# Second attention of a two-layer decoder: the weighted sums of a group of heads in one block at unit 4, instead of one portion each at units 3 to 6

### What does this kernel compute?

```python
def _L1_attn_ref(x, W_kqv, b_kqv, W_proj, b_proj, slopes):
    kqv = x @ W_kqv + b_kqv
    k, q, v = jnp.split(kqv, 3, axis=-1)
...
    attn = jnp.einsum('bqhd,bkhd->bhqk', q, k) * (1.0 / jnp.sqrt(jnp.float32(D)))
...
    bias = slopes[:, None, None] * jnp.tril(rel)
    bias = jnp.where(j > i, NEG_INF, bias)
    attn = jax.nn.softmax(attn + bias[None], axis=-1)
    y = jnp.einsum('bhqk,bkhd->bqhd', attn, v).reshape(b, s, e)
    return y @ W_proj + b_proj
...
x = x + _L1_attn_ref(_layernorm(x, axis=-1), ...)
```

### What does the change do?

`outputs` for all four portions is called at unit 4, after the unit's query score and ahead of its key score, instead of one portion at each of the units 3, 4, 5 and 6. `KEPT_AT` goes from 7 to 6: ScalarE copies `o_ps` one exponential earlier. The instructions and their operands are the same.

```diff
--- before.py
+++ after.py
@@ -2028,7 +2028,7 @@
     G = HEADS // GH
     UNITS = 3 * GH
     SCORES_AT = (1, 2, 1, 2, 1, 2, 1, 2, 0, 0, 0, 0)
-    TURN_AT, OUTPUTS_AT, KEPT_AT, TURN_OUTPUTS_AT = 9, 3, 7, 11
+    TURN_AT, OUTPUTS_AT, KEPT_AT, TURN_OUTPUTS_AT = 9, 4, 6, 11
 
 
     Q_UNITS = (((3, 0),), ((2, 0), (0, 3 * P)), ((1, 0),))
@@ -2291,8 +2291,9 @@
                             scored += 1
                         if u == TURN_AT and following[0] is not None:
                             turn_maxima(*following)
-                        if OUTPUTS_AT <= u < OUTPUTS_AT + TB and (gr or not first):
-                            outputs(*before, u - OUTPUTS_AT)
+                        if u == OUTPUTS_AT and (gr or not first):
+                            for t in range(TB):
+                                outputs(*before, t)
                         if gr == 0 and u in (0, 1, 8, 10):
                             project_v(b, (0, 1, 8, 10).index(u))
                         if gr == 1 and nxt is not None:
```

### Where does the old version spend its time?

One profiled execution on the slowest core, in us unless ns is written; L12 is line 12 of the kernel. 1 busy time (PEld: TensorE's weight loads), 2 busy tenths in 40 slices (PEclk: granted clock), 3 DMA queues, 4 the chain that ended last, 5 costly groups with the idle time before them and its releaser, 6 DMA issues. The chain is left out here.

```text
span 2602.9 us, 35946 instructions
## 1 busy us (share of the span) xinstructions
PE 2296.4 (88%) x11000; PEld 1606.9 (62%) x11001; DVE 1166.9 (45%) x3367; ACT 708.1 (27%) x1377; POOL 637.9 (25%) x804
## 2 busy tenths in 40 slices
PE   7996888639999578888888789898999999999998
PEld 4763555527777345555555467775777777777766
DVE  4553887533333356666765345543222222222234
ACT  2222554301111224444444322111122222222211
POOL 1113767653000323333322200105400000000053
PEclk9997998759999768989999889878999999999999
DMA  9910000222222232333333000153201111111033
GB/s 324 386 56 1 1 7 27 96 87 63 64 63 64 73 80 63 78 79 82 83 75 66 14 7 4 34 196 137 68 29 32 32 32 32 34 33 33 24 100 95
DMA packets 147319, 185.73 MB, mean 71 GB/s; under 512 B 21186, under 2 KB 115458, under 8 KB 146946
## 3 DMA queue, kind: packets, MB, share of 16 engines
q1 hardware_dynamic: 133298, 149.12, 19.8%
q0 software_dynamic: 12288, 33.57, 4.2%
q10 hardware_dynamic: 1616, 1.57, 0.2%
HBM read 75.68 MB, written 74.45 MB: 58 GB/s over the span
## 5 line engine op out<-in xcount | busy, mean ns | idle before, releaser
L1881 PE MATMUL e_up_ps<-e_wgu,e_xT 128*128 x1152 | 344.9, 452 | 0.0
L1987 DVE TENSOR_TENSOR e_h<-e_act_g,e_up_ps 128x344 f32<-128x344 f32 x208 | 106.6, 513 | 494.5 <-PE e_ht_ps L1888 394.5
L2420 DVE CUSTOM_DVE_ANT_0 a_s_ps<-a_s_ps,a_causal 128x512 f32<-128x512 f32 (+3 forms) x512 | 241.1, 516 | 119.7 <-PE a_s_ps L2205 111.7
L1914 ACT ACTIVATE e_act_g<-e_up_ps 128x344 f32<-128x344 f32 x208 | 95.2, 458 | 697.4 <-DVE e_h L1987 394.3
L1881 PEld LDWEIGHTS e_up_ps<-e_wgu,e_xT 128*128 128x128 f32 x1152 | 218.9, 190 | 103.7
L2344 ACT ACTIVATE a_prob<-a_st_ps 128x512 f32<-128x512 f32 (+1 forms) x384 | 197.7, 523 | 300.5 <-PE a_st_ps L2222 293.2
L1836 POOL DMA_INDIRECT e_wgu<-slots_y,slot x64 | 61.2, 956 | 662.3 <-DMA slots_y<-e_y 608.6
L2205 PE MATMUL a_s_ps<-a_ks,rf_qs 68*128 68x512 f32 (+3 forms) x512 | 156.1, 373 | 60.6 <-DVE a_most L2420 47.7
L2222 PE MATMUL a_st_ps<-rf_qs,a_ks 128*128 128x512 f32 (+3 forms) x512 | 189.3, 421 | 12.3 <-DMA rf_qs<-a_m_lo 9.3
L1897 PE MATMUL e_y_ps<-e_wd,e_hT 128*128 x864 | 198.4, 379 | 0.0
L2132 POOL TENSOR_SCALAR_AFFINE_SELECT a_prob<-a_prob 128x256 f32<-128x256 f32 x256 | 101.5, 421 | 372.7 <-ACT a_prob L2344 371.4
(11 more groups left out here) (417 smaller groups left out, 3849.5 us busy)
## 6 DMA issues: line engine op xcount, KB each, us to landing
slots_x<-zero_row SPq DMA_DIRECT2D x4, 8448.0 KB, 50.3
e_xin<-slots_x SPq DMA_DIRECT2D x144, 128.0 KB, 2.0
slots_y<-e_y SPq DMA_DIRECT2D x144, 128.0 KB, 1.7
e_w<-in_L_ffn_w SPq DMA_DIRECT2D x16, 512.0 KB, 9.5
rf_qs<-a_hi SPq DMA_DIRECT2D x32, 256.0 KB, 5.1
a_ks<-a_hi SPq DMA_DIRECT2D x32, 256.0 KB, 5.4
rf_qs<-a_lo SPq DMA_DIRECT2D x32, 256.0 KB, 6.4
a_ks<-a_lo SPq DMA_DIRECT2D x32, 256.0 KB, 7.3
```

The costliest lines, as they stand in the source:

```text
L1881: last = pe.matmul(up_ps[:, 2 * half_ + u_, 0:H], xT[:, j, k * P:(k + 1) * P], up[:, k, u_, half_ * H:(half_ + 1) * H], start=k == 0, stop ...
L1914: act.activation(act_g[:, :], up_ps[:, 2 * half_, 0:H], ACT.Silu).then_inc(gated, 1)
L1987: dve.tensor_tensor(h[:, half_ * H:(half_ + 1) * H], act_g[:, :], up_ps[:, 2 * half_ + 1, 0:H], ALU.mult).then_inc(h_kept, 1)
L2420: last = dve.tensor_tensor_reduce(s_ps[:, u % 2, off:off + cols], s_ps[:, u % 2, off:off + cols], causal[:, S - cols:], 1.0, -3.0e38, ALU. ...
```

### How long did it take before?

| | us |
|---|---|
| median of 3 runs | 2592.53 (2592.06 to 2614.16) |
| the profiled execution, its own time | 2604.88 |
| its span in the profile | 2602.9 |
| PE busy in the span | 2296.4 (88%) |
| DVE busy | 1166.9 (45%) |
| ACT busy | 708.1 (27%) |
| POOL busy | 637.9 (25%) |
| `s_ps` matmuls, L2205, 512 instructions | 156.1 |
| `st_ps` matmuls, L2222, 512 instructions | 189.3 |
| `o_ps` matmuls, L2236, 1024 instructions | 105.2 |

### What happened to the run time?

New time over old: 1.0066, so slower.

| | before | after |
|---|---|---|
| median, us | 2595.07 (2581.65 to 2614.16, 6 runs) | 2618.22 (2608.34 to 2624.82, 6 runs) |
| ratio to before | 1 | 1.0066, 95% interval 1.0037 to 1.0096 |
| span of the profiled execution, us | 2602.9 | 2606.5 |

The change makes the kernel slower by 0.66% (0.37 to 0.96%), about 17 us of 2600 (10 to 25 us; the two medians alone lie 23 us apart). The forecast was 2603 us, worked out as about 10 us above the 2592.53 us known of the kernel before; the measured median lies in the stated range, 15 us above that point.

The account below looks back on a forecast made before the run. The prediction took TensorE to set the pace. Per group, 1.0 us of new waits less 0.3 us regained and 0.4 us gained gave 0.3 us; times 31, about 10 us slower: 2603 us, 8 in 10 between 2578 and 2625.

Parts of the forecast that it names:

- TensorE sets the pace: Where the portions run, TensorE is busy 5.18 of 5.20 us, so only gaps on TensorE count, once per group.
- The gain, 0.4 us a group from fewer changes between kinds of matmul: At the four portions: one block takes about 2.3 us at full clock instead of 2.70 us, saving about 0.4 us a group.
- The cost, two new waits of about 0.7 and 0.5 us behind the block, none ahead of it: Units five to seven: TensorE's query scores, with two buffers, wait for VectorE; about 1.0 us a group after subtracting 0.2 us.
- a wait of before: Between the portions of the kernel before: an existing idle time of 0.22 us, taken off the new waits as 0.2 us.
- less 0.3 us regained: In a group's last units, ScalarE's slack and projections regain part of the delay: 0.3 us a group taken off.
- From the group to the kernel: Over the 31 groups with other work around: 0.3 us a group, about 10 us slower in all.
- The rival, a backlog of VectorE that hides the waits: VectorE works off its backlog under the block, later waits don't appear, 0.4 us a group stay: about 2580 us; no chance given.

### Why was the prediction right on the direction and short on the size?

**The main cause.** Four portions of weighted sums, which stood between TensorE's query scores, now stand in one block ahead of one key score. The changed kernel is slower because behind the block nothing stands between the query scores but key scores, and TensorE, with two buffers for query scores, waits for VectorE's reductions. In the stretch of this attention its matmuls waited for them 119 times in place of 53, 82.2 us in place of 42.7. With the reductions alone made shorter (over 128 keys each) the kernels with and without the block came out at 0.9834 and 0.9843 of the kernel before, too close to tell apart, and the block's cost at full clock fell from 0.79 to 0.25 us for each group of four heads.

**TensorE sets the pace.** The prediction counted gaps on TensorE alone, since it was busy for 5.18 of 5.20 us while the portions ran. That was right: the change adds no instruction, and the account closes on TensorE. In a group of 15.69 us before and 16.43 us after, idle time rose from 1.42 to 2.81 us and busy time fell from 14.27 to 13.62 us.

**The gain, 0.4 us a group from fewer changes between kinds of matmul.** The block itself took 2.29 us where the four portions took 2.70, 0.41 us less, as forecast. The forecast's way there had some luck: it took the last group's block, 4.05 us at a mean granted clock of 0.59, as if all of it had run at half the full clock (2.03 us), and added 0.27 us for edges; 4.05 x 0.59 gives 2.39 us, and in the changed kernel the block's matmuls show 2.36 us. But the matmuls' busy time fell by 0.65 us a group in all. The other 0.24 us came from neighbours: the key score of unit 6, behind one of the new waits, takes 0.40 us where it took 0.50 us. The cause of that part was not isolated. The Trainium skill, "TensorE: Matmul & The Clock Gate", section "Architectural detail: the array is 16× 32×32, not 1× 128×128", says that TensorE may pull weight loads ahead of matmuls in flight; the trace has a load for the key score at 1275.11 us under the query score that started at 1275.00 us, which agrees, but doesn't show that this is what shortens it.

**The cost, two new waits of about 0.7 and 0.5 us behind the block, none ahead of it.** The trace of the changed kernel shows 0.79 and 0.49 us, from the loop that was forecast: about 0.6 us from a query score's start to its reduction's, 0.9 us of reductions, then the next score may start. Ahead of the block the forecast had none, as the reduction would be done early. It was not quite: the last query score's weight load waited for it, and TensorE had a gap of 0.15 us.

**Where the sum failed.** The forecast took off 0.2 us for a wait of before, and 0.3 us for delay regained in the last units, and got 0.3 us a group. The wait of before was a weight load's, and cost the matmuls 0.03 us. And nothing was regained: from the key score of unit 7, behind the last of the new waits, to the transposition of the maxima that closes the group, TensorE is busy throughout in both kernels and takes 2.12 us in both. The term "less 0.3 us regained", for which the prediction gave no row, measured 0. These two terms are the step that failed, with the unforeseen 0.15 us; the larger gain (0.65 us, not 0.4) hid part of the error. The group of 15.69 and 16.43 us closes within 0.01 us: 0.79 + 0.49 + 0.15 - 0.03 = 1.40 us of idle time more (1.39 measured), 0.65 us of busy time less, 0.74 us longer. Over the four kinds of group it is 1.44 less 0.65, so 0.79 us, where 0.3 us was forecast.

**From the group to the kernel.** The kernel has 31 groups with other work around their sums. 31 x 0.79 = 24.5 us, which the ratio's 17 us (10 to 25) just includes. If there is a difference, it may lie in the granted clock. Over whole executions the changed kernel was granted 0.929 to 0.935 on the mean, the kernel before 0.919 to 0.933 (in its runs beside the experiments). Of runs with a mean of 0.929 or 0.930, five of the kernel before have a median of 2595.13 us and three of the changed one 2619.01 us: 24 us apart, as the groups at full clock say. Why the changed kernel has the higher mean wasn't tested; in the kept traces 11 of its 31 groups and 14 of the kernel before fall below full clock.

**The rival, a backlog of VectorE that hides the waits.** It was said that VectorE might work off a backlog under the block, and the time come to 2580 us. The backlog was there: two query scores were still to be reduced when the block began at 1270.84 us, and VectorE had both done by 1272.60 us, under the block. But that only made it sit idle for 1.47 us until the next score came, and the waits behind the block appeared all the same. It doesn't help that VectorE is free then: two scores fill the empty buffers at once, and the third waits until the first is reduced.

**Other explanations.** ScalarE was idle for 2.77 us under the block, but with short reductions it still is for 2.59 us, and the cost is a third. ScalarE's copy put back behind unit 7 gave 1.0070, against 1.0066 with it at unit 6: within noise of each other. With the query scores spread over units 5 to 8 the kernel with the block fell from 69.0 to 67.4 us for a sequence of four groups at full clock (whole executions from 1.0066 to 1.0018, intervals that overlap), and the one without the block didn't gain (65.9 to 66.5 us, 1.0022), as the cause above requires. It didn't return all: per sequence 3.1 us of idle time went, 1.4 us of busy time came back.

### What carries over to other kernels?

A piece of work between two others that share few buffers with a slower partner isn't only a cost at its place: it is what the engine does while the partner catches up. Before such pieces are merged, count the round of the loop they stand in (here 1.5 us for two scores) against what is left between its turns; what merging saved at its place was 0.41 us a group, what it uncovered 1.44 us of idle time. Such a merge costs less where the partner's round is short (0.25 in place of 0.79 us a group here), and its new place must be read against the order of every engine: two portions ahead of one key score made a chain over ScalarE and VectorE that ended in a wait of 1.98 us.

### What did the runs show of the hardware beyond that?

The busy time of matmuls can fall while the group that holds the same matmuls gets longer: 14.27 to 13.62 us busy in a group that went from 15.69 to 16.43 us. The Trainium skill, "Perfetto Trace Analysis", section "Identifying the Most-Contended Engine", says that the busy share of matmuls is not a good measure of how close a kernel is to its limit, since pipelined instructions look smaller in the trace; these figures agree. A wait seen in the trace isn't worth its length: with the block kept and the query scores spread, 3.1 us less idle time was 1.6 us less time.

The granted clock fell to 0.50, the lower of its two levels (1.2 of 2.4 GHz), behind a stretch of 2 us in which TensorE was busy for 0.38 us, in the kernel with two blocks of two portions; it was back at 0.91 of full speed in the stretch from 1250 us, about 6 us after the fall, and the group took 21.51 us (the same kind of group takes 18.14 us at full clock in the kernel before). The Trainium skill, "TensorE: Matmul & The Clock Gate", section "What's actually happening", says that the clock follows how busy the engine has been of late; this fall agrees in direction.
